# Matmuls into a free bank during a wait, VectorE's work in another order, and a shorter reciprocal square root

## What was changed

TensorE gets `stay_busy`: before it waits for the features of batch b+1 it multiplies eight times into the PSUM bank O[0], and, once the high half of the features is written, four times more; nothing reads these products, since the next value products into that bank start it anew. VectorE's layer norm statistics and the bias addition get places of their own between the copies of the transposed features: the statistics after the copy of group 1, the bias addition after that of group 2. The reciprocal norms go from a seed of two operations and three Newton steps (13 operations with the clamp) to a seed of one operation, one step of second and one of third order (9 operations), whose constant factor goes into the scale of the features.

```diff
+ROOT_SEED = 1596983876.0
+ROOT_FIRST = 2.8
+ROOT_GAIN = 1.8020301831312877
+ROOT_SCALE = -0.375 / ROOT_GAIN ** 5
...
+            def stay_busy(c, b, par, g, times):
+
+                if c is None:
+                    pe.wait_ge(o_read, HP * b + g - 1)
+                else:
+                    pe.wait_ge(feat_hi, c + 1)
+                for _ in range(times):
+                    pe.matmul(O[g % 2][:, :], ident16[:, :], qkT[:, par, g, 0, :], start=True, stop=True)
...
                 logits(3, 0)
                 if not last:
+                    stay_busy(None, b, par, 2, 8)
+                    stay_busy(b + 1, b, par, 2, 4)
                     if first:
                         pe.wait_ge(val_read, 2)
...
             def inverse_norms():

                 chain(dve.tensor_scalar(nrm[:, :], nrm[:, :], 1e-24, None, ALU.max))
-                dve.tensor_scalar(nhalf[:, :], nrm[:, :], -0.5, None, ALU.mult)
-                chain(dve.tensor_scalar(rs_b[:, :].bitcast(I32), nrm[:, :].bitcast(I32), 1, None,
-                                        ALU.logical_shift_right))
-                chain(dve.tensor_scalar(rs_a[:, :].bitcast(I32), rs_b[:, :].bitcast(I32), -1.0, float(0x5f3759df),
+                chain(dve.tensor_scalar(rs_a[:, :].bitcast(I32), nrm[:, :].bitcast(I32), -0.5, ROOT_SEED,
                                         ALU.mult, ALU.add))
-                for _ in range(3):
+
+                def error():
                     chain(dve.tensor_tensor(rs_b[:, :], rs_a[:, :], rs_a[:, :], ALU.mult))
-                    chain(dve.tensor_tensor(rs_b[:, :], rs_b[:, :], nhalf[:, :], ALU.mult))
-                    chain(dve.scalar_tensor_tensor(out=rs_a[:, :], in0=rs_b[:, :], scalar=1.5, in1=rs_a[:, :],
-                                                   op0=ALU.add, op1=ALU.mult))
+                    chain(dve.tensor_tensor(rs_b[:, :], rs_b[:, :], nrm[:, :], ALU.mult))
+                error()
+                chain(dve.scalar_tensor_tensor(out=rs_a[:, :], in0=rs_b[:, :], scalar=-ROOT_FIRST, in1=rs_a[:, :],
+                                               op0=ALU.add, op1=ALU.mult))
+                error()
+                chain(dve.scalar_tensor_tensor(out=rs_c[:, :], in0=rs_b[:, :], scalar=-10.0 / 3.0 * ROOT_GAIN ** 2,
+                                               in1=rs_b[:, :], op0=ALU.add, op1=ALU.mult))
+                chain(dve.scalar_tensor_tensor(out=rs_a[:, :], in0=rs_c[:, :], scalar=5.0 * ROOT_GAIN ** 4,
+                                               in1=rs_a[:, :], op0=ALU.add, op1=ALU.mult))

             def write_features(c):
...
-                chain(dve.tensor_copy(feat[:, :, 0:LINE], prodB[:, :, :]))
+                dve.tensor_copy(feat[:, :, 0:LINE], prodB[:, :, :]).then_inc(feat_hi, 1)
+                dve.wait_ge(feat_hi, c + 1)
...
                                   ALU.add).then_inc(y_read, 1)
+
+            def variance(c):
+
                 dve.wait_ge(y_read, c + 1)
                 for t in range(NT):
                     ins = dve.bn_stats(stats[:, t, :], ysum[:, t, :])
...
                         copy_feat(b + 1, 1 - par, g)
                         lower_weights(b, g)
+                        if g == 1 and not first:
+                            variance(b - 1)
+                        if g == 2:
+                            add_bias(b + 1, 1 - par)
                 if ahead(b):
                     copy_xT(b + 2)
-                if not last:
-                    add_bias(b + 1, 1 - par)
```

More of the change, by code:

```diff
@@ L151, in block_program @@
         nrm = sb_a("nrm", [P, NT * HH])
-        nhalf = sb_a("nhalf", [P, NT * HH])
+        rs_c = sb_a("rs_c", [P, NT * HH])
         rs_a = sb_a("rs_a", [P, NT * HH])
@@ L185, in block_program @@
         prodB_done = sem("prodB_done"); prodB_read = sem("prodB_read")
-        feat_done = sem("feat_done"); featT_full = sem("featT_full"); featT_read = sem("featT_read")
+        feat_hi = sem("feat_hi"); feat_done = sem("feat_done"); featT_full = sem("featT_full"); featT_read = sem("featT_read")
         s_full = sem("s_full"); s_exp = sem("s_exp"); masked = sem("masked"); pv_done = sem("pv_done")
@@ L1265, in write_features @@
             def write_features(c):
                 rs = spread(rs_a[:, :].rearrange("p (h o) -> p h o", o=1), 2, LINE)
-                chain(dve.scalar_tensor_tensor(out=prodB[:, :, :], in0=prodA[:, :, :], scalar=SPLIT_UP, in1=rs,
+                chain(dve.scalar_tensor_tensor(out=prodB[:, :, :], in0=prodA[:, :, :], scalar=SPLIT_UP * ROOT_SCALE, in1=rs,
                                                op0=ALU.mult, op1=ALU.mult))
                 dve.wait_ge(featT_full, HP * c)
-                chain(dve.tensor_copy(feat[:, :, 0:LINE], prodB[:, :, :]))
+                dve.tensor_copy(feat[:, :, 0:LINE], prodB[:, :, :]).then_inc(feat_hi, 1)
@@ L1424, in body @@
                 if last:
+                    variance(NB - 2)
                     read_logits(NB - 3)
@@ L1449, in lower_weights @@
                                              op1=ALU.subtract).then_inc(w_lo, 1)
-            per = 4 + (4 + 12 + 2) + 2 + 1 + 13 + 3
+            per = 4 + (4 + 9 + 1) + 2 + 1 + 13 + 3
             base[0] = count[0]
@@ L1560, in _ @@
             residual(NB - 1, 1)
+            variance(NB - 1)
             early(3)
```

## What the kernel has to compute

```python
def _plucker_lines(p1, p2):
    parts = [p1[..., i] * p2[..., j] - p1[..., j] * p2[..., i] for i, j in _PAIRS]   # six numbers
    lines = jnp.stack(parts, axis=-1)
    n = jnp.linalg.norm(lines, axis=-1, keepdims=True)
    return lines / jnp.maximum(n, 1e-12)
...
q = _plucker_lines(q1, q2).transpose(0, 2, 1, 3)
k = _plucker_lines(k1, k2).transpose(0, 2, 1, 3)
logits = jnp.einsum('bhtc,bhsc->bhts', q, k @ _J6.T) * _SCALE
attn = jax.nn.softmax(jnp.where(causal, logits, -jnp.inf), axis=-1)
o = jnp.einsum('bhts,bhsd->bhtd', attn, (x @ Wv.T + bv) by heads)
...
x = _layernorm(x + (o @ Wo.T + bo))
x = _layernorm(x + shared(x) + sum over the two chosen experts of score * expert(x))
```

## The kernel as it stood

| what | value |
|---|---|
| time, median of 3 (lowest to highest) | 1061.5 us (1056.87 to 1065.79) |
| the profiled execution: its own time, its span | 1065.81 us, 1064.0 us |
| mean granted TensorE clock | 0.87 |
| TensorE matmul busy | 799.0 us (75%) |
| VectorE busy | 684.2 us (64%) |
| ScalarE busy | 587.2 us (55%) |
| GpSimd busy | 623.9 us (59%) |
| chain that ended last, by engine | PE 48%, DVE 19%, issue 13%, ACT 8%, POOL 3% |

### Profiler output for the unedited kernel

One profiled execution on the slowest core, in us unless ns is written; L12 is line 12 of the kernel. 1 busy time (PEld: TensorE's weight loads), 2 busy tenths in 40 slices (PEclk: granted clock), 3 DMA queues, 4 the chain that ended last, 5 costly groups with the idle time before them and its releaser, 6 DMA issues.

```text
span 1064.0 us, 24749 instructions
## 1 busy us (share of the span) xinstructions
PE 799.0 (75%) x7672; PEld 500.4 (47%) x7673; DVE 684.2 (64%) x1842; ACT 587.2 (55%) x907; POOL 623.9 (59%) x907
## 2 busy tenths in 40 slices
PE   3478888889888888888888876787887778777400
PEld 2324444444444444444443345665666566666300
DVE  2657788887787788788787557564444444444384
ACT  1167877667676677667676733344444444444336
POOL 5155657777877687778687735024444444444484
PEclk9669998998899899999998988898889898898755
DMA  4000001101110111011001403621313131312195
GB/s 173 11 1 11 21 21 41 42 24 48 40 40 20 50 37 39 23 50 37 27 26 41 130 31 102 167 58 51 92 52 93 46 90 45 97 40 79 40 273 173
DMA packets 88398, 66.02 MB, mean 62 GB/s; under 512 B 8540, under 2 KB 78950, under 8 KB 88336
## 3 DMA queue, kind: packets, MB, share of 16 engines
q1 hardware_dynamic: 62672, 39.77, 13.3%
q0 software_dynamic: 8768, 17.07, 4.8%
q10 hardware_dynamic: 16896, 8.39, 2.7%
HBM read 34.50 MB, written 31.74 MB: 62 GB/s over the span
## 4 chain that ended last, share of the span: by engine, by line
PE 48%; DVE 19%; issue 13%; ACT 8%; POOL 3%; another core or an unknown queue 3%; DMA 2%; SPq 2%; ACTq 1%; DVEq 0%; POOLq 0%
PE S L885 12%; PE O L707 11%; PE S L692 6%; PE O L901 5%; PE W L672 3%; PE W L648 3%; DVE prodA L1238 3%; ACT hid L1149 2%; ACT res L1177 2%; ACT probs L1035 2%; DVE hid L1551 2%; PE W L732 1%; PE W L916 1%; PE W L744 1%
## 5 line engine op out<-in xcount | busy, mean ns | idle before, releaser
L1035 ACT ACTIVATE probs<-S 128x1024 f32<-128x1024 f32 x320 | 322.9, 1037 | 134.2 <-PE S L692 77.0
L546 POOL TENSOR_SCALAR_AFFINE_SELECT probs<-probs 128x256 f32<-128x256 f32 (+1 forms) x448 | 224.5, 527 | 150.6 <-ACT probs L1035 148.8
L600 POOL DMA_INDIRECT z_scratch<-y,rows x144 | 142.4, 989 | 195.3 <-ACT y L1122 162.5
L707 PE MATMUL O<-probs,v_aug 128*32 128x512 f32 (+3 forms) x2048 | 186.9, 487 | 9.7 <-POOL probs L546 9.5
L1551 DVE TENSOR_TENSOR hid<-hid 128x512 f16<-128x512 f32 x104 | 72.1, 693 | 170.1 <-ACT hid L1149 155.8
L1130 ACT ACTIVATE silu<-S 128x512 f32<-128x512 f32 x104 | 62.2, 598 | 198.2 <-PE S L885 146.3
L692 PE MATMUL S<-qkT 32*128 32x512 f16 (+3 forms) x1024 | 141.3, 319 | 32.0 <-PE S L692 17.1
L254 POOL DMA_INDIRECT rows_scratch<-xrow,slot_i x128 | 134.5, 1051 | 43.9 <-issue 28.1
L901 PE MATMUL O<-w_T,hid 128*128 (+1 forms) x1248 | 106.8, 239 | 54.9 <-DVE hid L1551 50.1
L885 PE MATMUL S<-xT_rt,w_T 128*128 128x256 f16 x864 | 126.3, 303 | 21.2 <-issue 13.9
L901 PEld LDWEIGHTS O<-w_T,hid 128*128 128x128 f16 x1248 | 88.6, 107 | 74.6 <-issue 54.3
(11 more groups left out here) (156 smaller groups left out, 1192.6 us busy)
## 6 DMA issues: line engine op xcount, KB each, us to landing
rows<-rows_scratch SPq DMA_DIRECT2D x72, 130.0 KB, 2.3
z<-z_scratch SPq DMA_DIRECT2D x32, 256.0 KB, 4.4
x_in<-in_L_attn_x ACTq DMA_DIRECT2D x16, 256.0 KB, 2.8
x_scratch<-x SPq DMA_DIRECT2D x16, 256.0 KB, 2.3
x1T_scratch<-x1T SPq DMA_DIRECT2D x16, 256.0 KB, 2.0
xT_sh<-x1T_scratch SPq DMA_DIRECT2D x16, 256.0 KB, 4.7
x_in<-x_scratch SPq DMA_DIRECT2D x16, 256.0 KB, 5.6
out<-res ACTq DMA_DIRECT2D x16, 256.0 KB, 3.0
```

The lines of the kernel that those rows point to most:

```text
L546: pool.affine_select(out=v, in_=v, compare_op=ALU.is_ge, fill=0.0, base=0, pattern=[[0, v.shape[1]], [1, P]], channel_multiplier=-1).then_ ...
L600: pool.indirect_dma_start(out=z_dram, in_=y[:, q, a, :], in_offset=None, out_offset=bass.IndirectOffsetOnAxis(ap=rows[:, q, a, P + 1:P + 2 ...
L707: mm = pe.matmul(O[g % 2][32 * j:32 * j + 32, kb * P:T], v_aug[:, par, kb, 4 * g + j, :], probs[:, g % 2, c, col:col + T - kb * P], start= ...
L1035: act.activation(probs[:, g % 2, c, :], S[(g + c) % 2][:, :], ACT.Exp, scale=-SCALE / SPLIT_UP ** 2).then_inc(s_exp, 1)
```

## Timing with the edit

Run time went up by 0.72%.

The changed kernel takes 1070.56 us (median of 33 runs, 1061.28 to 1085.81) against 1063.09 us of the kernel before in as many runs. The ratio is 1.0072, 95% interval 1.0052 to 1.0093: slower by 0.7%. In another session, on a chip where the kernel before takes 1079.5 us, the ratio is 1.0013 (0.9969 to 1.0057). The forecast was 1051 us, faster.

The account below looks back on a forecast made before the run. TensorE was taken to set the attention stage's pace, idle only where another engine owes it something. From 1061.5 us, 7 us for fill and clock and 3.6 us for norms came off: about 1051 us, between 1041 and 1064.

Parts of the forecast that it names:

- a drop of the clock follows the wait, and that full-width products in the wait prevent it: TensorE before the feature transposes: clock falls to 0.50 after a 1.47 us wait; holding it saves 0.87 us on value products.
- in each of 13 ordinary batches the fill exceeds the wait it replaces by 0.9 us and gives back 1.4 us, in all 7 us: TensorE's feature wait: fill adds 0.9 us; 0.6 from the mask wait and 0.87 from the clock return, net -0.55 per batch.
- the forecast's wait: TensorE's wait between group 3's scores (end 320.12 us) and the feature transposes (start 321.59): 1.47 us, ended by VectorE.
- the shorter norms buy nothing in an ordinary batch, and 3.6 us in the opening: VectorE's norm chain: four removed operations of 0.30 us save 1.2 us in each of two first batches and once in the opening.
- two waits taken as 6.5 us each: First two batches: TensorE was said to wait 6.5 us in each for the features themselves.
- the new order of the statistics and the bias addition touches only slack: VectorE: moving the statistics and bias addition touches only its slack; counted as nothing.
- The named way to the other side: Clock falls anyway, fill delays 13 batches by 0.9 us: +12 us, less 3.6, about 1070 us; slower overall given 0.14.

Follow-up runs that it names:

- the second trace: The changed kernel profiled once more with no edit, in an execution of 1074.57 us; that run's median was 1077.25 us, ratio 1.0013 to the kernel before.

## Afterwards

### Why the prediction was wrong

The forecast was 1051 us, by a sum of 10.6 us: 7 us from a fill that keeps the clock up, 3.6 us from shorter norms in the opening, nothing for VectorE's new order. The changed kernel took 1070.56 us against 1063.09 us (ratio 1.0072), and 1077.25 against 1079.52 us (ratio 1.0013) in another session, on a slower chip.

**The main cause: the fill and the shorter norms go at the same wait, the fill runs whether there is a wait or not, and VectorE's new order, which was counted at nothing, costs time.** In that other session the three parts were measured one on top of the other: the shorter norms alone took the kernel from 1079.52 us to 1062.34 (ratio 0.9866), the fill added to them brought it to 1071.10 (0.9964), and the new order added to both to 1077.25 (1.0013). That is -17.2, +8.8 and +6.2 us; what the norms give, the other two take back. With the new order and the short norms, and only the fill left out, the ratio was 0.9926. Without the norms the fill gained little: alone it took 1059.11 us against 1061.33 (ratio 0.9947, interval 0.9897 to 0.9997), though TensorE does wait about 1.5 us for the features there. The traces show why: with the norms four operations shorter, the features of an ordinary batch are ready within about 0.3 us of the scores, or long before them where the scores are late (in one batch features at 285.02 us, scores done at 286.89, transposes at 289.42). The fill takes 2.5 us in every batch. With the old norms it put 21 us between scores and transposes over 15 batches and took away 38 us of half clock; with the short norms, which had by themselves brought the half clock from 75 us to 55, it put in 32 us and took away 27.

**The steps, one by one.**

- *That a drop of the clock follows the wait, and that full-width products in the wait prevent it.* Right in the batches shown. In the fastest execution of the changed kernel (1054.46 us) the value products behind the fill ran at a clock of 1.00 and took 1.07 us instead of 1.94, and the mean clock rose from about 0.87 to about 0.89. With 72 one-column matmuls at the same place, 3.3 us long, the clock fell while they ran; the mean was 0.857 and the time 1106.29 us, a ratio of 1.039.
- *That in each of 13 ordinary batches the fill exceeds the wait it replaces by 0.9 us and gives back 1.4 us, in all 7 us.* This step failed: alone, where the forecast's wait exists, the fill gained 2.2 us by the medians and about 0.5% by the ratio, and on top of the short norms it cost 8.8 us. The sum was read from one batch in which the scores were on time and the clock fell right behind the wait, and taken for 13. In the trace of the kernel before, the wait is 1.4 to 2.9 us in ten of 15 batches and at most 0.4 us in the other five; the fill takes 2.5 us in all of them (the forecast had 2.3). In batches with late scores there is no wait at all, and all of its 2.5 us are added. The clock still falls in the changed kernel, less often (27 and 41 us at half clock in two traces, against 75).
- *That the shorter norms buy nothing in an ordinary batch, and 3.6 us in the opening.* About right behind the fill, and the size by luck: there they were worth 4.2 us (1081.41 us to 1077.25 us with fill and new order), which is not clear of the spread. The 3.6 us came from two waits taken as 6.5 us each; in the trace these are one wait of 12.6 us before the first transposes of all and one of 0.4 us. Without the fill the norms are worth 17 us. The forecast noted that the fill makes them worthless in ordinary batches, and did not ask what that gives away.
- *That the new order of the statistics and the bias addition touches only slack.* This step failed too. The order alone took 1068.40 us against 1061.33 us, ratio 1.0085 (1.0049 to 1.0122), and on top of fill and norms it added 6.2 us (1071.10 to 1077.25). Part of it can be seen in the opening batches, where VectorE also prepares the experts' weights: with the bias addition directly ahead of the copy of group 3, that copy starts 1.34 us after its transposes instead of 0.74, and in one such batch TensorE waited 1.49 us instead of 0.89 for it and the clock then fell to 0.50. Three opening batches together took 3.2 to 7.2 us longer. The order does remove 26.6 us of ScalarE's waiting for the bias addition, but ScalarE then waits 19.6 us for TensorE's points, and 69.7 us instead of 56.7 for scores.
- *The named way to the other side: the clock falls all the same, and the fill delays each batch by 0.9 us, about 1070 us.* That time is the one measured, but not for that reason alone: the clock fell less than before, and the missing wait and the order make up the rest. The match in time is partly luck.

What stays open: with the fill, the clock falls in fewer batches, but why it falls where it does in one execution and not in another (1061.28 to 1085.81 us for one program) was not settled. Nor was it settled where the rest of the new order's cost arises, beyond the opening. A fill that is skipped when the features are ready was not tried. The two ratios of the changed kernel, 1.0072 and 1.0013, come from different sessions, and the split between norms, fill and order is by medians of ten runs each; the time at half clock is from one trace of each kernel.

### What to carry to other kernels

A fill that is issued in program order is no fill but a fixed cost wherever the wait is absent; price it against the shortest wait of any batch, and not the one in the row that suggested it. When a change both shortens a wait and fills it, the two gains do not add: here the shorter norms alone were clearly faster (0.9866) and the fill alone barely (0.9947), and together they are worth less than the better one (0.9964). And operations moved into the slack of an ordinary round have to be checked in the first rounds as well, where other work uses that slack.

### What the runs showed of the hardware

- Twelve products of 512 columns in the wait went with a mean granted clock of 0.888 to 0.899 in the five traces that have them; 72 products of one column there with 0.857. They held TensorE for 3.3 us, the full-width ones for 2.5. In the batch shown of the one-column products the clock was 1.00 up to 302 us and 0.50 from 303 us on, while these products ran.
- Only 0.50 and 1.00 (1.2 and 2.4 GHz) stand in the clock records of the ten traces; what lies between in the windows are means. The Trainium skill, page "TensorE: Matmul & The Clock Gate", section "What's actually happening", says that "the default state is throttled, and activity releases the throttle", with these two levels; the traces agree with the two levels.
- A higher mean clock went with a longer time: 0.892 at 1067.3 us with fill and norms, 0.880 at 1063.6 us with the norms alone. The mean counts the fill's products too, which nothing uses.
- Where the fill itself fell into a stretch of half clock, it took 4.2 us instead of 2.5 (batch 11 of the second trace, from the end of the scores to the first transposes).
